# Moving the scratch stores of the expert weights and the last LayerNorm transposes in an attention and mixture-of-experts kernel

**Trace summary.** One profiled execution on the slowest core, in us unless ns is written; L12 is line 12 of the kernel. 1 busy time (PEld: TensorE's weight loads), 2 busy tenths in 40 slices (PEclk: granted clock), 3 DMA queues, 4 the chain that ended last, 5 costly groups with the idle time before them and its releaser, 6 DMA issues.

```text
span 3756.2 us, 44674 instructions; the slowest of 8 cores (3719.5 to 3756.2 us)
## 1 busy us (share of the span) xinstructions
PE 3162.2 (84%) x18304; PEld 1516.0 (40%) x18304; DVE 1073.9 (29%) x1436; ACT 666.5 (18%) x1097; POOL 135.5 (4%) x166
## 2 busy tenths in 40 slices
PE   4987539999588877999949877899994988699998
PEld 2444314444244343444424443344442444344443
DVE  3223312222132433222232144222222333422221
ACT  3433200000044430000015343000002443200000
POOL 0000000000000000000000000000000000000000
PEclk8877769999889887999979988899997988699999
DMA  9061491111411114111160102311115011411111
GB/s 180 1 157 46 85 252 23 17 18 17 128 69 46 46 41 145 17 22 18 17 190 1 62 29 98 94 17 18 21 19 185 1 68 46 158 17 17 18 17 23
DMA packets 74200, 229.60 MB, mean 61 GB/s; under 512 B 9298, under 2 KB 25682, under 8 KB 68754
## 3 DMA queue, kind: packets, MB, share of 16 engines
q0 software_dynamic: 37664, 58.94, 11.0%
q1 hardware_dynamic: 33890, 130.06, 9.7%
q10 hardware_dynamic: 2448, 37.75, 2.9%
HBM read 159.76 MB, written 92.27 MB: 67 GB/s over the span
## 4 chain that ended last, share of the span: by engine, by line
PE 75%; DVE 6%; DMA 5%; SPq 4%; issue 4%; ACT 3%; another core or an unknown queue 2%; ACTq 0%; DVEq 0%; POOL 0%; POOLq 0%
PE pb L127 73%; SPq L127 4%; DMA we<-scr_we 2%; PE pbt L127 2%; DVE attB L127 2%; ACT ktmp L127 2%; DVE st L127 1%; DMA wkv_s<-wkvT 1%; DMA wkv_s<-scr_wkv 1%; DVE r_all L127 1%; ACT attA L127 1%; DVE lnx L127 1%; DVE kv_s L127 0%; ACT q_s L127 0%
## 5 line engine op out<-in xcount | busy, mean ns | idle before, releaser
L127 PE MATMUL pb<-we,lhsT_lo 128*128 128x512 bf16 x4096 | 903.5, 382 | 27.6 <-DMA we<-scr_we 26.5
L127 PE MATMUL pb<-we,lhsT_hi 128*128 128x512 bf16 x4096 | 894.5, 379 | 0.0
L127 PEld LDWEIGHTS pb<-we,lhsT_lo 128*128 128x128 bf16 x4096 | 397.6, 98 | 531.1 <-issue 67.7
L127 PEld LDWEIGHTS pb<-we,lhsT_hi 128*128 128x128 bf16 x4096 | 400.8, 98 | 483.2
L127 PE MATMUL pb<-wkv_s,lnx 128*128 128x512 bf16 x2048 | 480.2, 398 | 56.7 <-DMA wkv_s<-scr_wkv 34.1
L127 ACT ACTIVATE q_s<-xres 128x1024 bf16<-128x1024 f32 x128 | 135.2, 1057 | 1838.2 <-DMA xres<-x 1506.9
L127 DVE TENSOR_TENSOR lhsT_hi<-lnx,z 128x4096 bf16<-128x4096 bf16 x64 | 146.7, 2292 | 691.6 <-PE pb L127 691.6
L127 PEld LDWEIGHTS pb<-wkv_s,lnx 128*128 128x128 bf16 x2048 | 205.8, 101 | 324.1 <-issue 127.9
L127 DVE TENSOR_TENSOR lhsT_lo<-lnx,z 128x4096 bf16<-128x4096 bf16 x64 | 146.7, 2292 | 646.4 <-PE pb L127 646.0
L127 PE MATMUL pb<-wp_s,attA 128*128 128x512 bf16 x1024 | 267.1, 408 | 0.0
L127 PE MATMUL pb<-lnx,wq_s 128*128 128x512 bf16 x1024 | 233.2, 388 | 9.0 <-ACT ktmp L127 8.6
(11 more groups left out here) (72 smaller groups left out, 1535.0 us busy)
## 6 DMA issues: line engine op xcount, KB each, us to landing
we<-scr_we SPq DMA_DIRECT2D x24, 2048.0 KB, 19.1
xres<-x SPq DMA_DIRECT2D x16, 2048.0 KB, 25.4
out<-xres SPq DMA_DIRECT2D x64, 512.0 KB, 2.6
out<-otmp POOLq DMA_DIRECT2D x128, 256.0 KB, 4.9
we<-ew POOLq DMA_DIRECT2D x8, 2048.0 KB, 38.0
scr_we<-we ACTq DMA_DIRECT2D x8, 2048.0 KB, 26.9
wkv_s<-scr_wkv SPq DMA_DIRECT2D x12, 1024.0 KB, 19.4
wq_s<-scr_wq ACTq DMA_DIRECT2D x3, 2048.0 KB, 12.8
```

What stands on the lines that cost most here:

```text
L127: last = getattr(eng, name)(*a, **kw)
```

**Old kernel.**

| | before |
|---|---|
| median of 2 runs | 3816.48 us (3760.53 to 3872.43) |
| the profiled execution | 3757.72 us |
| its span, slowest core (core 5) | 3756.2 us |
| spans of the other cores | 3719.5 to 3740.7 us |
| TensorE busy | 3162.2 us (84%) |
| VectorE busy | 1073.9 us (29%) |
| ScalarE busy | 666.5 us (18%) |
| share of the chain that ended last: TensorE, VectorE, DMA | 75%, 6%, 5% |
| mean granted TensorE clock, core 5 | 0.899 |

**Reference program.**

```python
# attention, on layernorm(x)
qkv = (x @ W_qkv.T).reshape(B, N, 3, h, d).transpose(2, 0, 3, 1, 4)
q = jnp.exp(-0.5 * jnp.square(q)); k = jnp.exp(-0.5 * jnp.square(k))
kv = jnp.einsum('bhnd,bhne->bhde', k, v)
z = 1.0 / (jnp.einsum('bhnd,bhd->bhn', q, k_sum) + 1e-06)
out = jnp.einsum('bhnd,bhde,bhn->bhne', q, kv, z)
return out @ W_proj.T + b_proj
# experts, on layernorm(x + attention), E = 8, K = 2
logits = jnp.einsum('bsd,ed->bse', x, gate_w) + gate_b
logits = jnp.where(keep > 0, logits, -jnp.inf)   # keep: the top 2
gate_score = jax.nn.softmax(logits, axis=-1)
expert_out = jnp.einsum('bsd,edo->bseo', x, expert_w) + expert_b
out = jnp.einsum('bseo,bse->bso', expert_out, gate_score)
```

**Modification.** In the gate's loop over the 16 tiles, one entry of `_ln2_pend` now goes out behind each tile's logits, in place of all four ahead of the loop. `emit_scratch_we` is called behind the expert loop of batch 0, in place of ahead of the top-2 selection.

```diff
-        while self._ln2_pend:
-            for engn, fn in self._ln2_pend.pop(0):
-                self.on(engn, fn)
-
         if cut == "p2":
+            while self._ln2_pend:
+                for engn, fn in self._ln2_pend.pop(0):
+                    self.on(engn, fn)
             cut_dump(); return
...
                 k.note_w("gate", "s_v", i)
             self.on("vector", f_ge)
+            if self._ln2_pend:
+                for engn, fn in self._ln2_pend.pop(0):
+                    self.on(engn, fn)
 
         self.bind_we_aliases()
...
             if e not in self._we_loaded:
                 self.emit_expert_load(e, b)
-        if b == 0:
-            self.emit_scratch_we()
         wetot = k.cnt("s_we")
...
         while self._pend_evac:
             for engn, fn in self._pend_evac.pop(0):
                 self.on(engn, fn)
+        if b == 0:
+            self.emit_scratch_we()
```

**Forecast.** Batch 0 before the expert products was taken as bound by loading expert weights, then a needlessly waiting chain. 3757.7 - 20.7 + 1 + 1 = 3739 us for the profiled core; 3740 us forecast for the timed run, range 3715 to 3790.

**After the run.** The edit saved 0.53% of the run time.

| | before | after |
|---|---|---|
| median of the timed runs | 3761.2 us (23 runs) | 3745.26 us (24 runs) |
| ratio of after to before, 95% interval | | 0.9947 (0.9929 to 0.9965) |
| the profiled execution | 3757.72 us | 3745.25 us |
| its span, slowest core | 3756.2 us (core 5) | 3743.7 us (core 0) |
| TensorE busy, slowest core | 3162.2 us | 3158.7 us |

The change makes the kernel 0.53% faster, 0.0053 x 3761.2 = 20 us. The medians contain executions in which one die ran at a lower clock; the ratio leaves them out, so it is the ratio that counts.

The account below looks back on a forecast made before the run.

Parts of the forecast that it names:

- What bounds the stage: Batch 0 between attention and expert products: loading the expert weights, then a chain that waits needlessly behind them.
- 20.7 us less, once: Batch 0: with the stores behind the expert loop, TensorE starts the expert products at about 511.2 instead of 531.9 us.
- The stores leave at the same time as before: Batch 0: the scratch stores still leave at about 511 us, as ScalarE has nothing to do in the expert loop.
- The gate loop costs 0 to 2 us over batches 1 to 3: Gate products alternating with the last four LayerNorm transposes: between 0 and +2 us for three batches.
- about 0.6 us later: Gate loop: the last four LayerNorm transposes end about 0.6 us later, the gate work about 1 us earlier.
- A colder start costs 1 us: Start of batch 0's expert products: may cost 1 us; the stretch after the wait ran at granted clock 0.91.
- The forecast of 3740 us, from 3739 us for the profiled core: Whole kernel: the terms summed to 3739 us for the profiled core, and 3740 us was forecast for the timed run.
- The strongest way to a slower end: First tiles' output accumulations meet 16.8 MB of stores and the clock falls further: 3780 us if both ate gain plus 20.

**Why the prediction was right, and where two of its terms were off.**

The main cause: in batch 0 ScalarE's program had the issuing of the expert-weight stores, with its wait for all expert loads, ahead of the Exp on which the whole softmax, score and scaled-token chain depends. That kept the chain from running while the weights landed. With the stores moved alone the first expert product starts 0.1 us after the weights have landed, in place of 20.7 us, and the kernel's ratio is 0.9948 (0.993 to 0.9965); with both edits it is 0.9947 (0.9929 to 0.9965). The gate-loop edit alone gave 1.0023 (0.9998 to 1.0048).

- **What bounds the stage** (the weights' landing, then a chain that needn't follow it): right. When ScalarE waited for the loads and did its Exps ahead of the stores, the chain behind the Exp still took 12.2 us and the ratio was 0.9979 (0.9962 to 0.9995). So about 8.5 us of the 20.7 were issuing and 12.2 us the chain.
- **20.7 us less, once:** right. The stretch from batch 0's last projection product to its first expert product fell from 104.8 to 84.4 us on the mean of eight cores. The section "🔬 Anatomy of one DMA — SWDGE (gpsimd) path" of the page "DMA: Bandwidth & Descriptors" of the Trainium skill says that a semaphore wait of a DMA happens on the sequencer that issues it, before dispatch. The trace agrees, on ScalarE's queue: before, ScalarE's Exp had its input at 452.58 us and ran at 519.81.
- **The stores leave at the same time as before:** right. They leave 84.2 us behind the last projection product after, 84.1 before. ScalarE has no work in the expert loop, so that placing the stores behind that loop in the source puts them only behind the two Exps in ScalarE's program.
- **The gate loop costs 0 to 2 us over batches 1 to 3:** the conclusion fits, and the step that was mis-sized is "about 0.6 us later". The last transposes start 1.5 us later (15.96 against 14.43 us behind the last projection product). The prediction did not say what empties the PSUM bank (TensorE's output memory) of the third gate product, which now stands ahead of the third transposes. That copy stands on VectorE behind the normalisation of the fourth token tile; in batch 1 of the profiled core: normalisations to 1400.17 us, copies from 1400.09 (starts and lengths are rounded), gate product 1400.39, transposes 1400.79. The gate's last product started 0.6 us earlier in place of 1. Neither moved the experts measurably, because the reload of the expert weights ends last there, with 10.45 us of TensorE idle in the profiled core's batch 1. That holds in 21 of the 24 cases of three batches and eight cores; in the other three (core 2 in batches 1 and 2, core 7 in batch 3) the weights had landed before the chain behind the gate ended, and TensorE's last wait, of 4.6 us, was for that chain.
- **A colder start costs 1 us:** not seen. The first 64 expert products took 15.3 to 16.8 us on the six cores of the kernel before where all 64 were recorded, and 15.3 to 16.7 us on the six such cores after; the first 28 us of the loop had a granted clock of 0.94, against 0.91.
- **The forecast of 3740 us, from 3739 us for the profiled core:** the timed median is 3745.26 us and the ratio times the median of before 0.9947 x 3761.2 = 3741 us. Two small charges that did not appear, 1 us each, are within the noise of this. The interval of the ratio is 14 us wide, so the agreement within 1 us is partly luck. The two profiled executions differ by 12.5 us only (3757.72 - 3745.25), with different cores as the slowest.
- **The strongest way to a slower end that the prediction named** (output accumulations that meet the stores, and a clock that falls because TensorE rested less): the first happened and cost nothing. The issues table of the kernel after, core 0, 505 to 600 us, has (KB each, median us to landing):

```profile
out<-otmp POOLq DMA_DIRECT2D x4, 256.0 KB, 10.7
```

Before, core 5, 526 to 600 us, the same row has 4.8 us. A landing of 10.7 us fits into the 28.7 us that a tile takes (the second tile's first product starts at 541.21 us, the third's at 569.92), and TensorE was busy 401.00 of the following 401 us. The clock did not answer: 0.85 in batch 1's attention stage in both kernels.

**What to carry to other kernels.**

A DMA issue takes its place in the program of the engine that issues it, with its wait and its issue time (8.3 to 8.5 us for eight stores of 2 MB here). Where that engine also owes a small result to a long chain, look for what it stands behind: the giveaway was a 0.22 us Exp with 77.49 us of idle time before it, and a wait row that named a third engine. Before counting on a move in the source, write down each engine's own order: here the place "behind the expert loop" and the place "behind the second Exp" are the same program. And when an alternation puts product n+2 between two pieces of work, what empties its bank has to be counted as well.

**What was not expected of the hardware.**

In the profiled runs of before and after, one pair of cores reached the end of batch 0's attention some 17 us behind the others (cores 4 and 5 before, last projection product at 425.0 and 426.3 us against 405.7 to 409.2; cores 0 and 1 after, both at 424.9 against 405.7 to 412.5), and in both a core of that pair was the slowest of the run. The windows of the kernel after, 120 to 200 us, show where it began. Core 0, of that pair:

```profile
120.00:180.00 60.00, 55.09 (x495) 28.07 (x496) 17.34 (x25) 24.33 (x43) 0.00 (x0) 0.85 0.01 2
180.00:200.00 20.00, 20.00 (x78) 8.30 (x77) 0.00 (x0) 8.80 (x15) 0.00 (x0) 0.81 0.00 0
```

Core 2, of the same die:

```profile
120.00:180.00 60.00, 54.63 (x500) 28.85 (x501) 17.34 (x25) 28.01 (x49) 0.00 (x0) 1.00 0.01 2
180.00:200.00 20.00, 17.44 (x196) 9.14 (x197) 2.99 (x9) 8.00 (x14) 0.00 (x0) 1.00 0.46 184
```

With the same program, core 0 had a mean granted clock of 0.85 and 0.81 where core 2 had 1.00, the 2.4 GHz level, and at 180 us core 2 was further in its program, as its DMA traffic (184 GB/s against 0) shows. In the profiled executions of three further variants of the kernel (only the stores moved, only the gate loop changed, and the wait kept with the stores behind both Exps) no core was below 0.97 between 120 and 200 us, and the last projection product came at 407.6 to 414.9 us. The Trainium skill's page "TensorE: Matmul & The Clock Gate", section "Seeing it yourself", tells of a third state at 13/16 of full speed (81.2%) that takes a whole die once three of its cores run dense products. The 0.81 of these rows fits the size, but here it took two of a die's four cores, and in the expert loop (539 to 940 us after) all eight cores were granted 1.00 while all were at work; where the page and these rows differ, the rows decide. What chose the pair stays open. It is a reason to compare distances within a core when an effect is as small as 20 us in 3750.
